# Decoder on 16 batches: keys and values of all contexts computed once ahead, instead of in every batch

## The chip, the cores and the metric

One core of a Trainium2 chip. The metric is the device time of one execution in microseconds; the median of three runs of the kernel before is 3963.97 us (3955.41 to 3964.61).

## The reference

The input `x` is (16, 256, 256): batch, tokens, width. A context of 77 rows of width 256 belongs to each batch. Six blocks follow one another, each with a residual and a norm, all in fp32:

```
x = norm(x + mamba(x))                          # a scan over 16 states per channel
x = norm(x + cross(x, ctx, ctx, mask_q))        # 16 heads of 16; keys and values from ctx
x = norm(x + ffn(x))                            # ternary weights, gelu, 256 -> 1024 -> 256
x = norm(x + causal(x))                         # 16 heads of 64, with its own residual and norm
x = norm(x + perceiver(ctx, x, mask_k))         # 16 heads of 64; keys and values from [norm(x), norm(ctx)]
x = norm(x + quantised_ffn(x))                  # scales are taken over the whole tensor
```

For this change two lines matter. The cross attention needs `ctx @ wk.T + bk` and `ctx @ wv.T`. The perceiver attends from 256 queries to 256 + 77 keys; its context part is `(norm(ctx) * w + b) @ Wk` and `@ Wv`. Neither depends on `x`, and both differ per batch only because the context does.

## The kernel before

The last block needs the maximum over all batches, so there are two phases. In the first the 16 batches run through five *strands*: front (projection, convolution, step sizes), scan, cross (cross attention and the ternary block), causal, and perceiver. A sixth, ahead, prepares weights of the second phase. A strand is a list of steps (`front_steps` ... `ahead_steps`), each with a due time, an engine, a cost, the steps that it follows and the PSUM banks that it takes. `plan` runs all strands of all batches together on five queues: at each point it takes, of the steps that could start on the engine free first, the one of lowest rank (earliest start, plus a handicap of its strand on this engine, less a little for lateness against the strand's begin plus the batch times the period). What comes out is one fixed order of steps per engine; on the chip every engine works through its list in that order and waits on semaphores. So five batches are under way at a time, and one strand's steps stand between those of the others.

A few steps carry the change. In cross, `cT` turns the 77 context rows, `cTx` evicts them, `ck` and `cv` (lines 1041, 1048) compute keys and values, `ckx` adds the bias, `cvx` (line 1196) copies the values into `vpad`, a tile in which each head has 32 columns with the other head's half zero, and `kb` (line 1202) spreads the keys into blocks. In perceiver, `lxa` to `lat` norm and turn the 256 rows of x, `cxa` to `ctx` do it for the context rows (lines 740 and 759 on `x_context`, line 1551), both into `x_kvT`, 333 columns. Then there are eight pairs of heads. For each, SyncE loads three weight blocks of 128 KB (`wl`), `qkv` (lines 1446, 1448, 1452) makes queries over 256 columns, keys over 333 and values in three blocks, `qkvx` (lines 1563, 1564) evicts them, and for each of two query tiles follow: `s` (lines 1464, 1467: two heads on the two halves of the rows, then the mask), `mx`, `ex`, `rc`, `nm`, `turn`, `tcx`, and after the second one `av` and `o`. The causal strand has the same shape without context: its `qkv` is lines 1117 and 1120, its `s` lines 1133 and 1136.

An fp32 matmul stands as two instructions in the profile. The weights of cross attention, c_wq to c_wo, share their tile with the ternary weights and are loaded again in every batch (`lc`, four of 256 KB).

## Time and profile before

| | |
|---|---|
| median of 3 runs | 3963.97 us |
| the profiled execution | 3964.47 us, its span 3962.7 us |
| TensorE matmuls | 3310.1 us busy, 84% of the span |
| TensorE weight loads | 2407.4 us, 61% |
| VectorE | 2720.8 us, 69% |
| ScalarE | 2264.0 us, 57% |
| GpSimd | 2070.7 us, 52% |
| mean granted clock of TensorE | 0.928 |

Busy time of matmuls counts from the issue of one to its modelled end, with those that overlap counted once. The first phase lasts to about 3570 us; the rest is the quantised block. A granted clock of 1 is 2.4 GHz, of 0.5 is 1.2 GHz, and a number between is a stretch with both. In a timeline of TensorE, the start of one group to the start of the next is the time that the group took the queue.

### The profile page before, as it was taken

Reading aid. Unit: us, or ns where it says so; the run is one execution under the profiler, and the core shown is the slowest. Engines: PE = TensorE matmul, PEld = TensorE weight load, DVE = VectorE, ACT = ScalarE, POOL = GpSimd, SP = SyncE. Lnnn points to the kernel's source line nnn. Section 1 sums busy time; section 2 is a strip of 40 time slices with the busy share of each in tenths; the row PEclk is TensorE's granted clock in tenths of the full one; section 3 lists DMA queues with packets and bytes.
Section 4 is the critical chain, followed back from the end, with each engine's and each line's share of the span. In section 5 each row is a group of like instructions: output and inputs, shape, how many; then the busy total and the mean of one; then the engine's idle time right before and its main releaser. Section 6 shows DMA issues by size and latency. Waiting matters only on the chain.

```text
span 3962.7 us, 52058 instructions
## 1 busy us (share of the span) xinstructions
PE 3310.1 (84%) x19044; PEld 2407.4 (61%) x19044; DVE 2720.8 (69%) x3799; ACT 2264.0 (57%) x5134; POOL 2070.7 (52%) x2001
## 2 busy tenths in 40 slices
PE   2157899888889898989898989898989899778978
PEld 1135667666667676767676767676766676553437
DVE  4877777686867777777777777777776742314885
ACT  3335575666666666666666666666666645433652
POOL 1566566566665656574757575756565542110321
PEclk7568999999999999999999999999999999889989
DMA  3012122121212212121212121212121222200002
GB/s 118 0 36 64 55 59 71 55 67 54 68 58 64 62 63 60 53 69 56 67 54 70 46 66 53 73 53 69 57 67 50 75 69 81 75 30 14 0 0 77
DMA packets 304303, 225.88 MB, mean 57 GB/s; under 512 B 25856, under 2 KB 298144, under 8 KB 299440
## 3 DMA queue, kind: packets, MB, share of 16 engines
q1 hardware_dynamic: 304048, 222.55, 18.3%
q8 instruction: 152, 2.49, 0.3%
q14 instruction: 103, 0.84, 0.1%
HBM read 209.90 MB, written 12.58 MB: 56 GB/s over the span
## 4 chain that ended last, share of the span: by engine, by line
PE 62%; DVE 15%; POOL 10%; ACT 5%; issue 5%; DMA 2%; SPq 1%; DVEq 0%; POOLq 0%; ACTq 0%
PE banks L1002 10%; PE banks L1485 5%; PE banks L1117 5%; POOL x_attn L1599 4%; PE banks L1475 4%; PE banks L1452 3%; PE banks L1095 3%; PE banks L1448 3%; PE banks L788 3%; PE banks L1446 3%; PE banks L1716 3%; PE banks L1464 3%; DVE states L958 2%; PE banks L1155 2%; PE banks L1725 2%
## 5 line engine op out<-in xcount | busy, mean ns | idle before, releaser
L1599 POOL TENSOR_SCALAR x_attn<-x_attn,x_stat 128x333 f32<-128x333 f32 x512 | 390.9, 777 | 436.7 <-DVE x_stat L1526 436.5
L958 DVE TENSOR_TENSOR_SCAN states<-decay,states 128x1024 f32<-128x1024 f32 x256 | 615.1, 2415 | 0.8 <-ACT decay L972 0.6
L972 ACT ACTIVATE decay<-dtT,a_neg 128x255 f32<-128x255 f32 x1024 | 443.2, 499 | 116.5 <-DVE states L958 111.3
L952 DVE TENSOR_TENSOR states<-uT,banks 128x1024 f32<-128x1024 f32 x256 | 310.5, 1214 | 172.6 <-POOL y_sum L989 120.4
L1580 ACT ACTIVATE x_attn<-banks 128x768 f32<-128x768 f32 x256 | 207.0, 809 | 375.1 <-PE banks L1475 375.0
L987 POOL TENSOR_TENSOR y_sum<-y_sum,states 128x512 f32<-128x512 f32 x256 | 334.8, 1308 | 160.3 <-DVE states L962 160.2
L1522 DVE TENSOR_REDUCE x_stat<-banks 128x2 f32<-128x666 f32 x256 | 215.9, 843 | 212.4 <-PE banks L1467 209.2
L989 POOL TENSOR_TENSOR y_sum<-y_sum,states 128x512 f32<-128x512 f32 x256 | 350.3, 1369 | 20.1
L1475 PE MATMUL banks<-ident,x_attn 128*128 128x128 f32 x1536 | 228.1, 287 | 128.5 <-POOL x_attn L1599 119.7
L1392 POOL TENSOR_SCALAR a_attn<-a_attn,a_stat 128x128 f32<-128x128 f32 (+1 forms) x512 | 282.9, 571 | 82.9 <-DVE a_stat L1255 82.7
L962 DVE TENSOR_TENSOR states<-states,banks 128x1024 f32<-128x1024 f32 x256 | 304.2, 1201 | 0.0
L1117 PE MATMUL banks<-x3T,a_weight 128*128 128x256 f32 x1024 | 281.4, 423 | 19.0 <-issue 10.3
L1475 PEld LDWEIGHTS banks<-ident,x_attn 128*128 128x128 f32 x1536 | 178.8, 146 | 178.5 <-POOL x_attn L1599 148.3
L1572 ACT ACTIVATE x_attn<-banks,x_stat 128x333 f32<-128x333 f32 x512 | 270.5, 540 | 20.1 <-DVE x_stat L1522 20.1
L1117 PEld LDWEIGHTS banks<-x3T,a_weight 128*128 128x128 f32 x1024 | 203.0, 209 | 69.2 <-issue 42.3
L1485 PE MATMUL banks<-x_attn,x_pair 128*64 128x256 f32 x1536 | 211.0, 413 | 37.1 <-ACT x_attn L1580 36.6
L1348 ACT ACTIVATE a_attn<-banks,a_stat 128x128 f32<-128x128 f32 (+1 forms) x512 | 208.5, 425 | 51.0 <-DVE a_stat L1250 50.9
L1250 DVE TENSOR_REDUCE a_stat<-banks 128x2 f32<-128x256 f32 (+1 forms) x256 | 130.2, 550 | 154.4 <-PE banks L1136 153.1
L1464 PE MATMUL banks<-x_pair 64*128 64x333 f32 x1024 | 213.4, 493 | 19.0 <-ACT x_pair L1564 15.1
L1340 ACT ACTIVATE a_pair<-banks 128x768 f32<-128x768 f32 x128 | 103.9, 812 | 207.5 <-PE banks L1120 207.5
L1376 POOL TENSOR_TENSOR c_attn<-c_attn,l_stat 128x1232 f32<-128x1232 f32 x64 | 149.0, 2330 | 136.1 <-DVE l_stat L1220 129.8
L1563 ACT ACTIVATE x_pair<-banks 128x845 f32<-128x845 f32 x128 | 112.3, 878 | 155.7 <-PE banks L1452 155.7
(256 smaller groups left out, 7753.4 us busy)
## 6 DMA issues: line engine op xcount, KB each, us to landing
cross_w<-w_ternary SPq DMA_DIRECT2D x32, 1024.0 KB, 4.8
a_weight<-a_wq_scaled SPq DMA_DIRECT2D x128, 128.0 KB, 2.5
a_weight<-a_wk SPq DMA_DIRECT2D x128, 128.0 KB, 2.5
a_weight<-a_wv SPq DMA_DIRECT2D x128, 128.0 KB, 2.4
x_weight<-p_wq_scaled SPq DMA_DIRECT2D x128, 128.0 KB, 2.5
x_weight<-p_wk SPq DMA_DIRECT2D x128, 128.0 KB, 2.5
x_weight<-p_wv SPq DMA_DIRECT2D x128, 128.0 KB, 2.4
wo<-a_wo SPq DMA_DIRECT2D x16, 1024.0 KB, 5.9
```

The source lines that it names most:

```text
L952: e.tensor_tensor(state[i], uT[b % 2][:, 2 * i:2 * i + 2, :].unsqueeze(2).to_broadcast([P, 2, 2, T]), each("B"), ALU.mult).then_inc(*S.inc ...
L958: e.tensor_tensor_scan(f, d, f, 0.0, ALU.mult, ALU.add).then_inc(*S.inc(b, s))
L962: e.tensor_tensor(state[i], state[i], each("C"), ALU.mult).then_inc(*S.inc(b, s))
L972: m = e.activation(decay[c // 2][:, c % 2, q, 1:T], dtT[b % 2][:, c, 1:T], ACT.Exp, scale=a_neg[:, c, 2 * n + q:2 * n + q + 1])
L987: e.tensor_tensor(part_of, part_of, state[i][:, :, 0, :], ALU.add).then_inc(*S.inc(b, ("acc", n, i, 0)))
L989: e.tensor_tensor(part_of, part_of, state[i][:, :, 1, :], ALU.add).then_inc(*S.inc(b, s))
L1002: m = e.matmul(bank[:, t * D:(t + 1) * D], lhs[:, c, t * P:(t + 1) * P], w[:, c, :], start=c == 0, stop=c == n - 1)
L1117: e.matmul(bank[:, i * T:(i + 1) * T], w[:, i, c, :], x3T[:, c, :], start=c == 0, stop=c == ND - 1)
L1464: e.matmul(both[:, j, 0:KEYS], sl[o:o + HD, t * P:(t + 1) * P], sl[o:o + HD, x_k0:x_k0 + KEYS], start=True, stop=False)
L1475: m = e.transpose(both[:, j, i * P:(i + 1) * P], x_probs[v % 2][:, j, i * P:(i + 1) * P], ident[:])
L1485: m = e.matmul(bank[o:o + HD, :], sl[:, at + o:at + o + HD], x_probsT[p % 2][:, j, i * T:(i + 1) * T], start=i == 0, stop=i == NK - 1)
L1599: m = e.tensor_scalar(pr, pr, stat[:, 2, j:j + 1], 1.0, ALU.mult, ALU.mult)
```

## The change

The four context tensors are computed once for all 16 batches by a new strand, `keys`, of one "batch", written to DRAM, and loaded per batch.

- `keys` loads all 1232 context rows, turns them (`rT`, `rTx`), computes the cross keys for four batches at a time (`ck`, 308 columns) and the cross values for two (`cv`), norms the rows (`n`), turns them again (`nT`, `nTx` with scale and bias), and for each of eight pairs and four groups of four batches computes the perceiver's keys (308 columns) and values (`xk`), evicts and stores them (`xkx`, `xks`). It uses tiles that the first batches do not need yet, so that some of their steps wait for it: the causal strand's `qkvx` for the stored cross keys, its `o` for the stored cross values, the cross strand's first load of ternary weights for `cv`, the perceiver's first norm and weight loads for the last `xk`, and `x_pads` for all stores.
- In cross, `cT`, `cTx`, `ck`, `cv`, `ckx` and `cvx` go; two loads (`kl`, `vl`) take their place, and `kb` comes earlier. `lc` loads two weights, not four.
- In perceiver, the context's norm, turn and eviction go. `qkv` works on 256 columns throughout, `qkvx` is one eviction of 768 columns. `s` takes 256 columns from the pair and 77 from a *slot*, one of three tiles that `cl` loads (105 KB: keys and values of this batch and pair). A slot is loaded when `av` of the pair three before is done.
- Setup: the zeroing of pads and of `vpad` goes; a zeroing of `a_aT` on GpSimd and of a row tile on VectorE come.
- The planner's numbers (begin, handicaps, EVEN, PERIOD) are other ones.

```diff
 def cross_steps(NF0, H):
-    add(0.6, "cT", PE, 0.3, [Far("cross", "ctxload", 1)], psum=(1, "cTx"))
-    add(1.2, "cTx", SCALAR, 0.31, ["cT"])
+    add(-12, "kl", SYNC, 0.1, [Far("keys", ("cks", 3), 0), Far("cross", "kb", 1)])
+    add(-11, "vl", SYNC, 0.1, [Far("keys", ("cvs", 7), 0), Far("cross", ("av0", 3), 1)])
-    add(2.4, "ck", PE, 0.6, ["cTx"], psum=(1, "ckx"))
-    add(2.6, "cv", PE, 0.9, ["cTx"], psum=(1, "cvx"))
-    add(4.8, "ckx", SCALAR, 0.6, ["ck", "cv"])
-    add(5.6, "cvx", DVE, 0.57, ["cv"])
-    add(6.4, "kb", DVE, 0.81, ["ckx"])
+    add(-4, "kb", DVE, 0.81, ["kl", Far("cross", "wo0", 1)])
...
 def perceiver_steps(NE, NT):
-    S.norm(6.2, "cx", [Far("perceiver", "ctxload", 1)], ["latT"])
-    add(10.3, "ctxT", PE, 0.3, ["cxc"], psum=(1, "ctx"))
-    add(10.9, "ctx", SCALAR, 0.83, ["ctxT"])
...
+        add(t - 8, ("cl", p), SYNC, 0.1, [("av", p - 3) if p > 2 else Far("perceiver", ("av", NE - 3 + p), 1), Far("keys", ("xks", NE - 1, 3), 0)])
-        add(t, ("qkv", p), PE, 3.3, ["lat", "ctx", ("wl", p)], psum=(2, ("qkvx", p)))
-        add(t + 0.5, ("qkvx", p), SCALAR, 1.16, [("qkv", p)] + after)
+        add(t, ("qkv", p), PE, 2.6, ["lat", ("wl", p)], psum=(2, ("qkvx", p)))
+        add(t + 0.5, ("qkvx", p), SCALAR, 0.82, [("qkv", p)] + after)
...
+def key_steps(NE):
+    for i in range(5):
+        add(i, ("rT", i), PE, 0.6, [Far("front", "xp", 0)], psum=(1, ("rTx", i)))
+        add(i + 1, ("rTx", i), SCALAR, 0.6, [("rT", i)])
+        S.norm(6 + 5 * i, ("n", i), [("nc", i - 1) if i else Far("front", "low", 0)], [("rT", i)])
+    for g in range(4):
+        for c in range(2):
+            t = 8 + 3 * g + c
+            add(t, ("ck", g, c), PE, 1.05, [("rTx", 4)], psum=(1, ("ckx", g, c)))
+            add(t + 1, ("ckx", g, c), SCALAR, 0.5, [("ck", g, c)] + ([("cks", g - 2)] if g > 1 else []))
+        add(t + 2, ("cks", g), SYNC, 0.1, [("ckx", g, 1)])
+    for h in range(8):
+        t = 20 + 2 * h
+        add(t, ("cv", h), PE, 1.75, [("rTx", 4)], psum=(1, ("cvx", h)))
+        add(t + 1, ("cvx", h), SCALAR, 1.0, [("cv", h)] + ([("cvs", h - 2)] if h > 1 else []), [("cvx", h, 0)])
+        add(t + 2, ("cvs", h), SYNC, 0.1, [("cvx", h)])
+    for i in range(5):
+        add(38 + i, ("nT", i), PE, 0.6, [("nc", i)], psum=(1, ("nTx", i)))
+        add(39 + i, ("nTx", i), SCALAR, 1.15, [("nT", i), ("cv", 7), ("ck", 3, 1)])
+    add(43, "zero", POOL, 2.0, [("nT", 4)])
+    for p in range(NE):
+        t = 46 + 12 * p
+        add(t - 16, ("wl", p), SYNC, 0.2, [("xk", p - 2, 3)] if p > 1 else [])
+        for g in range(4):
+            n = 4 * p + g
+            add(t + 3 * g, ("xk", p, g), PE, 2.8, [("nTx", 4), ("wl", p)], psum=(2, ("xkx", p, g)))
+            add(t + 3 * g + 3, ("xkx", p, g), SCALAR, 1.15, [("xk", p, g), "zero"] + ([("xks", (n - 3) // 4, (n - 3) % 4)] if n > 2 else []))
+            add(t + 3 * g + 4, ("xks", p, g), SYNC, 0.1, [("xkx", p, g)])
...
-EVEN, PERIOD = 0.0035, 193
+EVEN, PERIOD = 0.0046, 191
-    "perceiver": Lean(426, {PE: 0.01, DVE: 0.32, SCALAR: 0.31, POOL: 1.47}),
+    "perceiver": Lean(410, {PE: 0.01, DVE: 0.33, SCALAR: 0.32, POOL: -0.15}),
+    "keys": Lean(88, {PE: 0.99, DVE: 0.67, SCALAR: 7.26, POOL: 10.79}),
...
 def tensor_perceiver, k == "s":
-                    e.matmul(both[:, j, 0:KEYS], sl[o:o + HD, t * P:(t + 1) * P], sl[o:o + HD, x_k0:x_k0 + KEYS], start=True, stop=False)
+                    e.matmul(both[:, j, 0:T], sl[o:o + HD, t * P:(t + 1) * P], sl[o:o + HD, x_k0:x_k0 + T], start=True, stop=True)
+                for j in range(2):
+                    o = j * HD
+                    e.matmul(both[:, j, T:KEYS], sl[o:o + HD, t * P:(t + 1) * P], slot[o:o + HD, 0:S2], start=True, stop=False)
...
 def tensor_keys, k == "xk":
+                for c in range(ND):
+                    e.matmul(both[:, 0, 0:4 * S2], w[:, 1, c, :], contextT[:, c, of * 4 * S2:(of + 1) * 4 * S2], start=c == 0, stop=c == ND - 1)
+                for i in range(4):
+                    at = (4 * of + i) * S2
+                    for c in range(ND):
+                        m = e.matmul(both[0:S2, 1, i * P:(i + 1) * P], contextT[:, c, at:at + S2], w[:, 2, c, :], start=c == 0, stop=c == ND - 1)
...
 def sync_perceiver
+            elif s[0] == "cl":
+                g.wait_all(pairs_stored)
+                    g.wait_ge(*(X.done(b, ("av", p - 3)) if p >= 3 else X.done(b - 1, ("av", NE - 3 + p))))
+                e.dma_start(slot_of(b, p)[0], pair_dram[b, p]).then_inc(*slot_load[(b * NE + p) % 3].inc())
```

## Rows read from the trace of the kernel before

**Rows 1.** Stretches: length, busy us of PE, PEld, DVE, ACT, POOL; granted clock; DMA.

```profile
100.00:209.00 109.00, 17.17 (x60) 9.95 (x58) 87.02 (x69) 35.91 (x71) 57.81 (x41) 0.55 0.00 0
209.00:317.00 108.00, 66.04 (x274) 49.35 (x274) 83.17 (x98) 47.96 (x89) 59.50 (x33) 0.72 0.15 53
317.00:440.00 123.00, 94.68 (x536) 70.32 (x536) 98.27 (x119) 67.91 (x167) 86.25 (x74) 0.86 0.13 38
2075.00:2177.00 102.00, 84.72 (x528) 62.45 (x528) 78.31 (x91) 67.52 (x165) 74.62 (x70) 0.93 0.24 71
2177.00:2278.00 101.00, 96.22 (x606) 73.17 (x603) 73.25 (x133) 61.35 (x148) 50.89 (x53) 1.00 0.17 52
3263.00:3434.00 171.00, 147.70 (x923) 111.14 (x922) 52.93 (x114) 81.04 (x213) 42.65 (x72) 0.94 0.21 63
```

**Rows 2.** Timeline of VectorE: start, length, line; the perceiver's residual add of three batches.

```profile
643.36 0.69 DVE L1529 TENSOR_TENSOR x<-x,banks 128x512 f32<-128x512 f32 x1 [1.76 <-PE banks L1002]
...
3263.22 0.69 DVE L1529 TENSOR_TENSOR x<-x,banks 128x512 f32<-128x512 f32 x1 [7.21 <-PE banks L1002]
...
3434.31 0.69 DVE L1529 TENSOR_TENSOR x<-x,banks 128x512 f32<-128x512 f32 x1 [12.36 <-PE banks L1002]
```

**Rows 3.** Chain of waits of 643 to 3263 us, shares by line.

```profile
by line: PE banks L1002 12.3%; PE banks L1485 5.8%; PE banks L1117 5.8%; POOL x_attn L1599 5.4%; PE banks L1475 4.6%; issue 4.2%; PE banks L1452 4.0%; PE banks L1095 3.4%; PE banks L1448 3.4%; PE banks L788 3.1%; PE banks L1446 3.1%; PE ban
```

**Rows 4.** Timeline of TensorE at full clock, 2001 to 2024 us: start, length, line.

```profile
2001.83 1.01 PE L1041 MATMUL banks<-c_kvT,cross_w 128*128 128x77 f32 x8
2002.68 1.03 PE L1048 MATMUL banks<-cross_w,c_kvT 128*77 128x256 f32 x4
2003.64 0.87 PE L1155 MATMUL banks<-a_attn,a_pair 128*64 128x256 f32 x8
2004.44 1.99 PE L1117 MATMUL banks<-x3T,a_weight 128*128 128x256 f32 x8
2006.27 1.05 PE L1120 MATMUL banks<-a_weight,x3T 128*128 128x128 f32 x8
2007.25 2.61 PE L1058 MATMUL banks<-c_work,c_kvT 64*128 64x308 f32 x16
...
2010.72 0.93 PE L1133 MATMUL banks<-a_pair 64*128 64x128 f32 x8
2011.57 0.39 PE L1136 MATMUL banks<-causal,ident_bf 128*128 128x256 bf16 x2
...
2019.20 1.13 PE L1446 MATMUL banks<-x_kvT,x_weight 128*128 128x256 f32 x4
2020.17 1.28 PE L1448 MATMUL banks<-x_kvT,x_weight 128*128 128x333 f32 x4
2021.30 1.49 PE L1452 MATMUL banks<-x_weight,x_kvT 128*128 128x128 f32 x12
2022.71 0.83 PE L1464 MATMUL banks<-x_pair 64*128 64x333 f32 x4
2023.38 0.20 PE L1467 MATMUL banks<-bias_rows,ones_bf 64*128 64x77 bf16 x2
2023.51 0.87 PE L1145 MATMUL banks<-ident,a_attn 128*128 128x128 f32 x6
```

**Rows 5.** Groups by form: line, engine, shapes, count, busy us, mean ns.

```profile
L740 DVE BATCH_NORM_STATS2 x_norm_st<-x_context 77x6 f32<-77x256 f32 x16 | 6.6, 413 | 0.0
...
L759 DVE TENSOR_SCALAR x_pair<-x_context,x_norm_mv,x_norm_r 77x256 f32<-77x256 f32 x16 | 7.5, 467 | 1.2 <-POOL x_norm_r L753 1.2
...
L1196 DVE COPY vpad<-banks 77x128 f32<-77x128 f32 x32 | 7.8, 282 | 42.5 <-PE banks L1048 42.5
...
L1563 ACT ACTIVATE x_pair<-banks 128x845 f32<-128x845 f32 x128 | 112.3, 878 | 155.7 <-PE banks L1452 155.7
...
L1564 ACT ACTIVATE x_pair<-banks 77x128 f32<-77x128 f32 x128 | 34.1, 266 | 0.0
```

**Rows 6.** DMA issues: count, KB each, median us from issue to landing.

```profile
a_weight<-a_wk SPq DMA_DIRECT2D x128, 128.0 KB, 2.5
```

More of the change, by code:

```diff
@@ L305, in cross_steps @@
     add(45.2, "xa", DVE, 0.7, ["wo0", "bo"])
-    add(43.5, "lw1", SYNC, 0.2, ["wo0"])
+    add(43.5, "lw1", SYNC, 0.2, ["wo0", Far("keys", ("cv", 7), 0)])
     S.norm(46.8, "ln2", ["xa"])
@@ L656, in decoder_kernel, with attention_tiles @@
         l0_stat = sb(ph1, "l0_stat", [P, NT, 2, H])
-        def attention_tiles(name, pair_columns, turned):
+        def attention_tiles(name, turned):
             aT = sb(ph1, name + "_aT", [P, NE, T])
-            pairs = [sb(ph1, f"{name}_pair{i}", [P, pair_columns]) for i in range(2)]
             attn = sb(ph1, name + "_attn", [P, 4 * PW + 4 * turned])
@@ L704, in scale @@
             return scales[:, n, 2:3], scales[:, n, 3:4]
-        order, place, before = plan((X, A, C, S, R, Q), 8, LEANS, EVEN, PERIOD)
-        psum = Psum(place, before, (R, S, C, A, X, Q))
+        order, place, before = plan((X, A, C, S, R, K, Q), 8, LEANS, EVEN, PERIOD)
+        psum = Psum(place, before, (R, S, C, A, X, K, Q))
         def f_banks():
@@ L1602, in sync_perceiver @@
         def sync_perceiver(e, g, b, s):
[L1603 to L1605 removed]
+            if s == "mload" and b + 1 < B:
+                g.wait_ge(*X.done(b, "mask"))
                 for j in range(2):
@@ new lines, in vector_keys @@
+        def vector_keys(e, g, b, s):
+            k, i = s
+            row = lambda j: context_rows[:, 2 * i + j, :]
+            if k == "na":
+                g.wait_ge(*context_load.at(2))
+                if i:
+                    g.wait_ge(*K.done(0, ("nc", i - 1)))
+                norm_1(e, g, K, 0, of_context(i), x_norm, row, 1e-5, NT)
+            elif k == "nc":
+                g.wait_ge(*K.done(0, ("rT", i)))
+                norm_2(e, g, K, 0, of_context(i), x_norm, row, row, NT)
@@ L1625, in first_phase_over @@
         def first_phase_over(g):
-            for strand in (R, S, C, A, X, Q):
+            for strand in (R, S, C, A, X, K, Q):
                 for marks in strand.marks.values():
@@ L1872, in _ @@
             for strand, b, s in order[PE]:
-                {"front": tensor_front, "scan": tensor_scan, "cross": tensor_cross, "causal": tensor_causal, "perceiver": tensor_perceiver, "ahead": tensor_ahead}[strand](e, g, b, s)
+                {"front": tensor_front, "scan": tensor_scan, "cross": tensor_cross, "causal": tensor_causal, "perceiver": tensor_perceiver, "keys": tensor_keys, "ahead": tensor_ahead}[strand](e, g, b, s)
             for s in F.steps:
@@ L1929, in _ @@
                     m.then_inc(*SD.inc(0, "x_pads"))
-                {"front": vector_front, "scan": vector_scan, "cross": vector_cross, "causal": vector_causal, "perceiver": vector_perceiver, "ahead": vector_ahead}[strand](e, g, b, s)
+                {"front": vector_front, "scan": vector_scan, "cross": vector_cross, "causal": vector_causal, "perceiver": vector_perceiver, "keys": vector_keys, "ahead": vector_ahead}[strand](e, g, b, s)
             for s in F.steps:
@@ L1954, in _ @@
                             *SA.inc(0, ("scaled", i)))
-                {"front": scalar_front, "scan": scalar_scan, "cross": scalar_cross, "causal": scalar_causal, "perceiver": scalar_perceiver, "ahead": scalar_ahead}[strand](e, g, b, s)
+                {"front": scalar_front, "scan": scalar_scan, "cross": scalar_cross, "causal": scalar_causal, "perceiver": scalar_perceiver, "keys": scalar_keys, "ahead": scalar_ahead}[strand](e, g, b, s)
             for s in F.steps:
@@ L1981, in _ @@
                         e.tensor_tensor(setup_w[i], setup_w[i], ternary[i], ALU.add).then_inc(*SG.inc(0, ("ternary", i)))
-                {"front": gpsimd_front, "scan": gpsimd_scan, "cross": gpsimd_cross, "causal": gpsimd_causal, "perceiver": gpsimd_perceiver}[strand](e, g, b, s)
+                {"front": gpsimd_front, "scan": gpsimd_scan, "cross": gpsimd_cross, "causal": gpsimd_causal, "perceiver": gpsimd_perceiver, "keys": gpsimd_keys}[strand](e, g, b, s)
             for s in F.steps:
@@ L2034, in _ @@
                     e.dma_start(w2_dram, setup_w[1].rearrange("p (c n) -> p c n", c=NF0)).then_inc(*ternary_store.inc())
-                {"cross": sync_cross, "causal": sync_causal, "perceiver": sync_perceiver, "ahead": sync_ahead}[strand](e, g, b, s)
+                {"cross": sync_cross, "causal": sync_causal, "perceiver": sync_perceiver, "keys": sync_keys, "ahead": sync_ahead}[strand](e, g, b, s)
             first_phase_over(g)
```

343 lines of the change are left out of this document (222 added, 121 removed).

## Prediction

> **What bounds the kernel now.** I read the stretches first, then the interval between batches, then the chain of waits. The program is a pipeline of five strands over 16 batches, and its end is the moment when the last batch leaves the perceiver strand plus a second phase of some 400 us that the change leaves alone. So I asked what sets the distance between two batches. In the stretches [rows 1] TensorE is nearly idle while the first batch runs its scan (17.17 of 109 us busy, granted clock 0.55), fills up from there (66.04 of 108, 94.68 of 123), and in a period of the steady part it is busy 84.72 of 102 us in the half in which VectorE's work of the front falls, and 96.22 of 101 us in the other. The perceiver's residual add marks a batch's end: from batch 0 at 643.36 to batch 13 at 3263.22 us there are 13 intervals, 201.5 us each [rows 2]. In the next one (to 3434.31) the scans are over: VectorE is busy only 52.93 of 171 us, TensorE still 147.70, and the interval is shorter than before. So over most of a period the matmul queue is what runs out last, with VectorE and GpSimd taking over for the part around a perceiver's start. The chain of waits of 643 to 3263 us agrees: its longest pieces are lines of TensorE [rows 3].
>
> How much of a step on TensorE lies on that chain? Line 1452 (values of the perceiver) has 4.0% of 2620 us, 105 us. It runs 8 times per batch at 1.41 us (from its start to the next group's, 2021.30 to 2022.71 [rows 4]), in 13 batches 147 us: 71% on the chain. Line 1448 (its keys): 3.4%, 89 us, of 13 x 8 x 1.13 = 118 us: 76%. I take 74%.
>
> **What leaves each batch.** All times are from the start of a group to the start of the next one, at full clock [rows 4]. Perceiver projection: 0.97 + 1.13 + 1.41 = 3.51 us for 256 query columns, 333 key columns and three value blocks. Afterwards it has 256, 256 and two blocks, which is exactly the causal strand's projection, lines 1117 and 1120: 1.83 + 0.98 = 2.81 us. Saved 0.70, eight times, 5.6 us. Cross attention loses its keys (line 1041, 0.85) and values (line 1048, 0.96); the four small transposes of the context rows have no row of their own, at most 0.11 each as line 1041's instructions, 0.4 together. In sum 7.8 us.
>
> **What each batch gains on TensorE.** The scores of the perceiver, one group of four instructions over 333 columns (0.67) and the mask (0.13), become four over 256, four over 77 and the mask. The nearest row is the causal score, line 1133: eight instructions on the same halves of the rows, four of 256 and four of 128 columns, 0.85 us. That bounds the new one at 0.85 + 0.13 = 0.98 against 0.80 now; from below it is 0.80, since the columns are the same. I take 0.88, nearer the middle because 77 is less than 128: +0.08, 16 times, +1.3 us (0 to 2.9). Were the eight to run one after another, as line 1446 (0.97 for four) and line 1041 (0.85 for eight, so 0.42 for four), it would be 1.39 + 0.13, +11.5 us per batch; the row of the same form speaks against it. Net 7.8 - 1.3 = 6.5 us per batch, of which 74% on the chain: 4.8.
>
> **The other engines.** VectorE loses the norm of the context (0.41 + 0.47, small pieces beside) and the two copies into vpad (0.56): 1.4 us [rows 5]. ScalarE loses line 1564 (0.27, eight times), 77 of the 845 columns of line 1563 (0.08 of its 0.88, eight times), and the evictions of keys and turned context. Both are mostly off the chain; a context norm stands just where VectorE is the late engine, so I add 0.2. That makes 5.0 us per batch, and over 16 batches **-80 us**.
>
> **The loads that replace it.** Per batch SyncE issues eight loads of 105 KB (128 rows of 820 bytes), one of keys (79 KB) and one of values (158 KB), and two weight loads of 256 KB and two of context go. A weight load of 128 KB lands in 2.5 us [rows 6], and DMA is busy at 0.17 to 0.24 [rows 1], so the transfers themselves cost nothing. Their cover is the third slot: the load for pair p waits for the values product of pair p-3, and a pair takes some 25 us (201.5 / 8), so it has about two pairs of time. Behind that wait SyncE holds the next weight loads; these have a pair of time too. Cost taken: 0; without cover, up to 2.5 us per pair, 16 x 8 x 2.5 = 320 us.
>
> **What the new strand costs.** 32 steps of four instructions of 308 columns (at most 1.13, as line 1448's 333) and sixteen of 128 columns (1.88 at line 1452's rate): 3.0 us each, 96 us. Values of the cross attention, 8 steps of eight instructions at line 1048's 0.24: 15. Its keys, 8 steps at most 1.13: 9. Ten transposing steps: 5. Together 125 us of TensorE, as much as 16 x 7.8 = 125 us that leave: **the work isn't less, it is moved**. The place has room: until 440 us TensorE is idle for 92 + 42 + 28 us in three stretches of rows 1, and before them more. What can make batch 0 later is VectorE, busy 87.02 of the 109 us in which batch 0's scan sets the pace: five norms of two row tiles, twice 0.88 us each [rows 5], 9 us, partly in its 22 idle us. Against it stands a clock of 0.55 and 0.72 in which batch 0's own matmuls run now, and which steadier work should raise. From 209 to 317 us TensorE is busy 66 us; at 0.95 of the clock this would be 50, so up to -16. ScalarE gets 32 x 2 evictions of 0.27 to 0.88 us, beside 73 idle us in the same stretch. Its 44 stores (32 of 420 KB) fall where the DMA share is 0.00 to 0.15: 0. New waits on batch 0's way: SyncE's first load of ternary weights waits for the cross values, with all later loads queued behind it, and ScalarE's first causal evictions wait for the stored cross keys and values, with every later eviction behind them. These steps come before the 96 us of key steps in the strand, while batch 0 leaves the scan only at 209 us: 0 while that order holds, and without it the late or slower case below. I take **+6 us**, between -16 and +10.
>
> **Sum.** The profiled execution took 3964.47 us, half a microsecond above the median of the three runs shown. 3964.5 - 80 + 6 = **3890 us**. Its own range, with 60% to 100% of the 6.5 us on the chain, 0 to 2.9 us for the scores, and -16 to +10 at the start: 3845 to 3930.
>
> **Rivals.**
> - *VectorE sets the period.* For it: 78.31 of 102 us busy in the first half, and GpSimd and VectorE pieces in the chain there. Then only the 1.4 us of VectorE count: -23 + 6, 3947 us. Against it is the interval after 3263 us, in which TensorE stays as busy with VectorE at a third. The Trainium skill, Perfetto Trace Analysis, section Identifying the Most-Contended Engine, says that busy matmul time misjudges TensorE, that its weight loads' share should be looked at, and that the engine with the highest occupancy is the one to optimise. By that rule VectorE (0.77, 0.73) stands above TensorE's weight loads (0.61, 0.72 [rows 1]) and this rival is the forecast. 15%.
> - *The strand comes too late to hide.* Its steps wait for the context, for all of batch 0's projection in the front and for ten evictions, and it shares TensorE's one queue with the first batches. If half of its 125 us falls after 317 us, where TensorE is busy 77 to 97%, that half is paid: 3890 + 62 = 3952. 9%.
> - *Slower: batch 0 waits behind the strand.* Mechanism: queues run in written order, so a step of 3 us ahead of a scan's broadcast or a cross step delays VectorE's scan, and the perceiver's first norm waits for the last key step and its stores. If the whole 125 us went on batch 0's way, at full clock, 3890 - 6 + 125 = 4009. It decides from the point where the first perceiver result (643.36 now) comes more than 80 us later. Against it: from 100 to 209 us TensorE has only 17 us of work, so a key step finds the queue empty most of the time and is over in 3 us. 8%.
> - *Slower: the scores run one after another* (+11.5 per batch on TensorE against 7.8 saved, 74% of it, 16 batches): 3970 + 44 = 4014. 4%.
> - *Slot loads come late:* 0.6 us per pair eats the gain, 16 x 8 x 0.6 = 77: about 3967. 4%.
>
> **How the numbers follow.** The forecast has 60%. A measurement of this kernel can tell about 0.3%, 12 us, from no change. Faster by more: the forecast, the VectorE rival and half of the late strand, 79%. Within: the other half and the slot loads, 9%. Slower: the two slower rivals, 12%. The range that leaves out no more than two in ten goes from 3842 (some more than the forecast's own) up to 3960, which takes in VectorE's rival and the late strand.
>
> **What would show it.** Perceiver projections of about 2.8 us and score groups of 0.8 to 0.98 us; intervals of about 196.5 us between residual adds; the key steps done before the first perceiver's norm, with TensorE's stretch from 100 to 317 us far fuller at a clock nearer 1; the first perceiver result within 10 us of 643. Wrong, if the intervals stay near 201 with TensorE's idle time grown, or if that first result moves out by tens of us.

## The result, and the profile after

The changed kernel took 3896.95 us (median of 4 runs, 3891.41 to 3904.86) against 3963.36 us: ratio 0.9838 [0.9817, 0.986], 66 us faster. Its profiled execution took 3891.41 us, the lowest of the four, with a span of 3889.5 us, 73.2 below that of before. Where these 73 us lie is told by the timeline of VectorE after, the perceiver's residual add of batches 0, 13, 14 and 15 (start, length, line), which answers to [rows 2]:

```profile
656.72 0.69 DVE L1557 TENSOR_TENSOR x<-x,banks 128x512 f32<-128x512 f32 x1 [1.99 <-PE banks L1051]
...
3197.32 0.69 DVE L1557 TENSOR_TENSOR x<-x,banks 128x512 f32<-128x512 f32 x1 [5.58 <-PE banks L1051]
...
3357.68 0.69 DVE L1557 TENSOR_TENSOR x<-x,banks 128x512 f32<-128x512 f32 x1 [12.27 <-PE banks L1051]
...
3493.37 0.69 DVE L1557 TENSOR_TENSOR x<-x,banks 128x512 f32<-128x512 f32 x1 [16.92 <-PE banks L1051]
```

Batch 0 comes 13.4 us later (656.72 against 643.36). The 13 intervals from there take 195.4 us each instead of 201.5: 79.3 us less. The next one takes 160.4 instead of 171.1, the last one 135.7 instead of 132.2 (before's batch 15 came at 3566.5). What follows is unchanged. +13.4 - 79.3 - 10.7 + 3.5 = -73.1.

The stretches of after in the filling of the pipeline (columns as in [rows 1]):

```profile
100.00:209.00 109.00, 76.17 (x414) 60.93 (x415) 88.30 (x80) 60.21 (x135) 59.86 (x42) 0.81 0.33 93
209.00:317.00 108.00, 79.64 (x455) 63.62 (x454) 86.08 (x92) 54.32 (x104) 63.52 (x37) 0.87 0.28 87
317.00:440.00 123.00, 99.33 (x638) 77.91 (x637) 103.39 (x115) 66.55 (x172) 84.87 (x73) 0.97 0.39 83
```

The new strand sits where TensorE was idle: 76.17 us busy instead of 17.17 in the first stretch [rows 1], and the granted clock is 0.81, 0.87 and 0.97 where it was 0.55, 0.72 and 0.86. It is nearer to the 2.4 GHz level of the two, with TensorE busier. The steady part, first before, then after:

```profile
656.00:3196.00 2540.00, 2261.04 (x14052) 1700.58 (x14052) 1871.05 (x2672) 1596.25 (x3892) 1564.10 (x1534) 0.96 0.21 62
```

```profile
656.00:3196.00 2540.00, 2236.28 (x14733) 1732.06 (x14732) 1893.11 (x2683) 1591.24 (x3815) 1661.69 (x1550) 0.96 0.22 66
```

TensorE is busy 89% of the time before and 88% after. Per interval that is 179.4 us (2261.04 / 2540 x 201.5) and 172.1 us: 7.3 us less, of which 6.1 reach the interval. The chain of waits of after, 656 to 3197 us, answers to [rows 3]:

```profile
by line: PE banks L1051 7.1%; PE banks L1147 6.8%; POOL x_attn L1617 5.5%; PE banks L1510 4.7%; issue 4.0%; PE banks L1520 3.0%; DMA cross_w<-w_ternary 3.0%; PE banks L837 3.0%; PE banks L1150 2.9%; POOL y_sum L975 2.7%; DVE states L1007 2.
```

The perceiver's projection lines, 3.4% and 4.0% before, are no longer among the first, and a DMA is on the chain that was not: the load of the cross attention's second ternary weight, called w2 here. The waits of TensorE over 656 to 3196 us (us in total, times, longest) give its size, before and after:

```profile
PE banks L1002 <- DMA cross_w<-w_ternary: 7.0, 13, 1.5
```

```profile
PE banks L1051 <- DMA cross_w<-w_ternary: 68.0, 13, 6.5
```

TensorE is ready for w2's product 5.2 us per batch before its 1 MB has landed; before it was 0.5. TensorE's timeline of after shows the new projection and scores at full clock ([rows 4] before):

```profile
2063.74 1.90 PE L1479 MATMUL banks<-x_room,x_weight 128*128 128x256 f32 x8
2065.47 1.05 PE L1482 MATMUL banks<-x_weight,x_room 128*128 128x128 f32 x8
2067.47 0.70 PE L1496 MATMUL banks<-x_room 64*128 64x256 f32 x4 [0.95 <-issue]
2067.98 0.38 PE L1499 MATMUL banks<-x_room 64*128 64x77 f32 x4
2068.16 0.23 PE L1502 MATMUL banks<-bias_rows,ones_bf 64*128 64x77 bf16 x2
2068.32 0.39 PE L988 MATMUL banks<-bc_split,sel 96*128 96x256 bf16 x2
```

The projection takes 1.73 us from start to start and then 1.05, 2.78 together (forecast 2.81, before 3.51). A score group takes 0.85 us from its start to the next group's (forecast 0.88, before 0.80).

### The profile page after: what moved, and what is told of

Same layout as the page of the kernel before. It is cut to its first block, busy times and chain, and to the rows that moved or that the text cites. A ratio compares the mean times of both kernels' runs of the same rounds, so it can differ in the third digit from the quotient of the medians.

```text
span 3889.5 us, 54255 instructions
## 1 busy us (share of the span) xinstructions
PE 3300.6 (85%) x20076; PEld 2479.0 (64%) x20076; DVE 2714.2 (70%) x3736; ACT 2249.9 (58%) x5029; POOL 2155.9 (55%) x1992
## 4 chain that ended last, share of the span: by engine, by line
PE 47%; DVE 20%; POOL 16%; issue 6%; ACT 5%; DMA 3%; SPq 2%; DVEq 0%; POOLq 0%; ACTq 0%
PE banks L1051 7%; PE banks L1147 5%; POOL x_attn L1617 4%; PE banks L1510 4%; PE banks L1520 3%; PE banks L837 3%; PE banks L1479 3%; PE banks L1877 3%; POOL series L971 2%; PE banks L1150 2%; DVE states L1007 2%; DMA cross_w<-w_ternary 2%; PE banks L1886 2%; PE banks L1163 2%; POOL y_sum L975 2%
## 5 line engine op out<-in xcount | busy, mean ns | idle before, releaser
L1617 POOL TENSOR_SCALAR x_attn<-x_attn,x_stat 128x333 f32<-128x333 f32 x512 | 366.3, 729 | 568.3 <-DVE x_stat L1554 566.9
L1007 DVE TENSOR_TENSOR_SCAN states<-decay,states 128x1024 f32<-128x1024 f32 x256 | 636.3, 2499 | 2.2 <-ACT decay L1021 2.1
L1036 POOL TENSOR_TENSOR y_sum<-y_sum,states 128x512 f32<-128x512 f32 x256 | 338.1, 1321 | 135.7 <-DVE states L1011 135.2
L1410 POOL TENSOR_SCALAR a_attn<-a_attn,a_stat 128x128 f32<-128x128 f32 (+1 forms) x512 | 316.0, 634 | 67.7 <-DVE a_stat L1280 67.6
L1038 POOL TENSOR_TENSOR y_sum<-y_sum,states 128x512 f32<-128x512 f32 x256 | 329.7, 1288 | 20.1
L1479 PE MATMUL banks<-x_room,x_weight 128*128 128x256 f32 x1024 | 260.3, 397 | 4.9 <-ACT a_attn L1365 1.5
L1147 PEld LDWEIGHTS banks<-x3T,a_weight 128*128 128x128 f32 x1024 | 203.9, 210 | 58.9 <-issue 31.2
L1479 PEld LDWEIGHTS banks<-x_room,x_weight 128*128 128x128 f32 x1024 | 189.9, 195 | 62.4 <-issue 38.3
L1520 PE MATMUL banks<-x_attn,x_room 128*64 128x256 f32 x1536 | 205.7, 405 | 12.7 <-ACT x_attn L1600 10.1
L799 POOL TENSOR_TENSOR c_norm_r<-c_norm_t,constants 128x2 f32<-128x2 f32 x48 | 62.8, 1309 | 276.6 <-DVE c_norm_t L793 276.5
L1051 PE MATMUL banks<-cross_w,c_attn 128*128 128x256 f32 x512 | 146.1, 455 | 78.8 <-DMA cross_w<-w_ternary 73.5
```

The source lines that it names most:

```text
L1007: e.tensor_tensor_scan(f, d, f, 0.0, ALU.mult, ALU.add).then_inc(*S.inc(b, s))
L1036: e.tensor_tensor(part_of, part_of, state[i][:, :, 0, :], ALU.add).then_inc(*S.inc(b, ("acc", n, i, 0)))
L1038: e.tensor_tensor(part_of, part_of, state[i][:, :, 1, :], ALU.add).then_inc(*S.inc(b, s))
L1051: m = e.matmul(bank[:, t * D:(t + 1) * D], lhs[:, c, t * P:(t + 1) * P], w[:, c, :], start=c == 0, stop=c == n - 1)
L1147: e.matmul(bank[:, i * T:(i + 1) * T], w[:, i, c, :], x3T[:, c, :], start=c == 0, stop=c == ND - 1)
L1410: m = e.tensor_scalar(pr, pr, stat[:, 2, i:i + 1], 1.0, ALU.mult, ALU.mult)
```

## Experiments: what sets the interval

Two changes to the kernel before, with its order kept: one takes off TensorE about what the change takes off per batch (and some ScalarE with it), the other is meant to take off VectorE what the change takes off there.

```diff
-                    e.matmul(bank[:, x_k0:x_k0 + KEYS], w[:, 1, c, :], x_kvT[:, c, 0:KEYS], start=c == 0, stop=c == ND - 1)
-                for i, at in enumerate((x_v0, x_v0 + P, x_w0)):
+                    e.matmul(bank[:, x_k0:x_k0 + T], w[:, 1, c, :], x_kvT[:, c, 0:T], start=c == 0, stop=c == ND - 1)
+                for i, at in enumerate((x_v0, x_v0 + P)):
...
-                    for c in range(ND):
+                    for c in range(1):
                         m = e.matmul(bank[:, c2 * S2:(c2 + 1) * S2], W["c_wk"][:, c, c2 * P:(c2 + 1) * P], ctxT[:, c, :],
...
```

> The kernel before with its own order of steps, but without most of TensorE's work on the context: the perceiver's keys stop at 256 columns and its third value block is left out (its eviction too), and the cross attention's keys and values take one of two terms. That is 0.70 x 8 + 0.9 = 6.5 us of TensorE per batch, about what the change takes away net, and 2.7 us of ScalarE. The output lacks the context's part. TensorE sets the period: 74% of 6.5 us, 16 times, -77, so 3887 us; at least -45 although the order was planned for the old lengths. VectorE sets it: VectorE's work stays, so -10 at most, 3953 us.

```diff
-                norm_1(e, g, X, b, of("cx"), x_norm, lambda i: x_context[0:S2, :], 1e-5, 1, S2)
+                norm_1(e, g, X, b, of("cx"), x_norm, lambda i: x_context[0:S2, 0:16], 1e-5, 1, S2)
...
-                    m = e.tensor_copy(vpad[:, par::2, par * HD0:(par + 1) * HD0],
+                    m = e.tensor_copy(vpad[:, 0:1, 0:HD0],
...
```

> The kernel before with its own order, but VectorE's context work cut: statistics and norm of the context rows on 16 of 256 columns, and one small copy into vpad for two large ones, some 1.2 us of VectorE less per batch. The output is not the reference's for that part. TensorE sets the period: 0 to -6 us, 3958 to 3964. VectorE sets it: 16 x 1.2 = -19 or more, 3945 us or less.

The first took 3896.73 us, 0.9833 [0.9817, 0.9849]; the second 3960.1, 0.9992 [0.9983, 1.0001]. The second doesn't test what it was made for, since VectorE's work didn't get shorter. The copies into vpad fell from 7.8 to 2.7 us in all and the statistics from 6.6 to 2.6, but the norm on 16 columns took longer than that on 256 (16.1 us in all instead of 7.5, [rows 5]):

```profile
L759 DVE TENSOR_SCALAR x_pair<-x_context,x_norm_mv,x_norm_r 77x16 f32<-77x16 f32 x16 | 16.1, 1008 | 3.7 <-POOL x_norm_r L753 3.0 <-PE banks L995 0.7
```

VectorE is busy for 2720.7 us there and for 2720.8 us before, so 0.9992 says nothing about it. What decides is the first run, over 13 intervals before and then there (columns as in [rows 1]):

```profile
643.36:3263.22 2619.86, 2334.71 (x14526) 1755.10 (x14525) 1912.76 (x2762) 1638.26 (x3991) 1594.42 (x1567) 0.96 0.21 62
```

```profile
634.30:3206.07 2571.77, 2267.40 (x14032) 1718.58 (x14031) 1912.42 (x2762) 1615.39 (x3887) 1593.28 (x1567) 0.95 0.21 63
```

VectorE's work is whole (147.1 us busy per interval in both), and the run still gains 66 us where the expectation allows 10 if VectorE sets the interval. ScalarE lost 1.8 us of busy time per interval with it, half of the 3.7 us that the interval lost, so ScalarE alone can't make the gain; its share was not separated. So the interval follows TensorE's work. Residual adds of batch 0 and 13 with less on TensorE:

```profile
634.30 0.69 DVE L1529 TENSOR_TENSOR x<-x,banks 128x512 f32<-128x512 f32 x1 [1.75 <-PE banks L1002]
...
3206.07 0.69 DVE L1529 TENSOR_TENSOR x<-x,banks 128x512 f32<-128x512 f32 x1 [7.20 <-PE banks L1002]
```

197.8 us each: 3.7 of the 6.5 us taken away reach the interval (57%) when the order stays, and batch 0 gains 9 us. By busy time, as the 6.1 of 7.3 us above are counted, it is 3.7 of 5.2 us (179.6 to 174.4 per interval), 71%, at a granted clock of 0.95 instead of 0.96.

**Work or order.** The diff changes the work and the planner's numbers. Each alone; the diff is that of the kernel before with the new numbers, and the other kernel is the changed one with the reverse:

```diff
-EVEN, PERIOD = 0.0035, 193
+EVEN, PERIOD = 0.0046, 191
-    "perceiver": Lean(426, {PE: 0.01, DVE: 0.32, SCALAR: 0.31, POOL: 1.47}),
+    "perceiver": Lean(410, {PE: 0.01, DVE: 0.33, SCALAR: 0.32, POOL: -0.15}),
...
```

> The kernel before with the changed kernel's numbers for the planner (begin, handicaps, EVEN, PERIOD), all work as before. If the gain comes from the work that moved: no gain from the numbers, between -10 and +50 us, 3953 to 4013, since they were not chosen for these steps. If the gain is the order's: -40 us or more, 3924 or less.

> The changed kernel with the planner's numbers of the kernel before (those of the new strand kept). If the gain comes from the work that moved: at least half of the 66 us stays, 3897 to 3930. If it is the order's: 3950 or more.

The new numbers on the old work took 4007.66 us, 1.0116 [1.0101, 1.0132]: the gain doesn't come from the numbers alone. The old numbers on the new work took 4145.58 us, 1.046 [1.0445, 1.0476], far inside the 3950 or more that stood for the order: it doesn't come from the work alone either. It takes the moved work and an order made for it. The 13 intervals are 205.7 us there, longer than before's 201.5 with less to do per batch; why was not tried. Batch 0's residual add comes at 788.49 us, 145 us later than before. The chain of waits from 100 to 210 us of that run and the stretch from 100 to 209 us say why:

```profile
by line: DMA pair_kv<-x_attn 62.5%; PE banks L1695 11.1%; PE banks L1691 6.4%; ACT x_attn L1755 4.0%; ACT x_attn L1754 3.9%; DVE a_attn L2081 3.0%; DVE x_attn L2083 3.0%; ACT x_attn L2113 1.9%; issue 1.8%; DVE x_attn L2081 1.4%; ACT m_tmp L
```

```profile
100.00:209.00 109.00, 87.12 (x623) 76.46 (x621) 6.10 (x3) 35.59 (x69) 8.90 (x4) 0.92 0.88 147
```

The strand's evictions (L1754, L1755) stand ahead of batch 0's steps in ScalarE's queue and wait for the strand's own stores (pair_kv), three buffers in turn. DMA is busy for 0.88 of this stretch, and VectorE for 6.10 us; before, it ran batch 0's scan in this stretch, 87.02 us [rows 1]. That is the rival "batch 0 waits behind the strand", but by another way than the prediction described: through ScalarE and the stores, which it had put at 0, and not through steps of 3 us in TensorE's queue. Only the new numbers keep it away.

## Experiments: how well the strand is hidden

In the changed kernel the strand's largest part, the products of the perceiver's keys and values (lines 1691 and 1695), done twice and halved:

```diff
+                for again in range(2):
...
```

```diff
-                for c in range(ND):
+                for c in range(1):
...
-                    for c in range(ND):
+                    for c in range(1):
...
```

> The changed kernel with each of the 32 key steps of the new strand computed twice, in the same order of steps: 96 us more of TensorE at full clock. If the strand is hidden in TensorE's idle time at the start: +0 to +25 us (3897 to 3922). If it stands on batch 0's way: +70 to +96, 3967 or more.

> The changed kernel with each of the 32 key steps at one of its two terms, so 48 us less of TensorE at the start; the context's part of the output is wrong by the left out term. Hidden: 0 to -6 us. On batch 0's way: -35 to -48, 3862 or less.

Twice: 3951.34 us, 0.997 [0.9958, 0.9982], 54 us more than the changed kernel. It lies between the two expectations. All of it is at the start; batch 0's residual add comes 59 us later:

```profile
715.72 0.69 DVE L1557 TENSOR_TENSOR x<-x,banks 128x512 f32<-128x512 f32 x1 [1.98 <-PE banks L1051]
```

Half: 3899.24 us, 0.984 [0.9823, 0.9856], the same as the changed kernel. It took less off than planned: 34.8 us on these two lines (106.7 to 71.8), because the granted clock fell with the work, to 0.77, 0.80 and 0.90 in the three stretches from 100 to 440 us where it was 0.81, 0.87 and 0.97. On balance the strand's TensorE work costs nothing as it is; what it would cost at an unchanged clock isn't shown. The room is nearly used up: of 96 us more, about 40 are hidden.

## Experiments: why batch 0 is later

My step put the later start on VectorE's five norms.

```diff
-            row = lambda j: context_rows[:, 2 * i + j, :]
+            row = lambda j: context_rows[:, 2 * i + j, 0:16]
```

> The changed kernel with the five norms of the new strand on 16 of 256 columns, some 7 us of VectorE less at the start; the context isn't normed beyond these columns. If VectorE is what makes batch 0 later (its first perceiver result stands 13.4 us later than before): that result 5 to 9 us earlier and the time -5 to -9 us. If it is TensorE's or ScalarE's queue: within 2 us.

3898.88 us, 0.9836 [0.9821, 0.9851], batch 0 at 667 us: VectorE isn't it. With 7 us of work less on VectorE, batch 0 is even 10 us later than in the profile of the changed kernel, which was the fastest of its four executions; so two single profiles can differ by some 10 us in batch 0's moment for reasons other than the edit. GpSimd's timeline (start, length, line, idle time before) then showed something that had moved. Before:

```profile
47.56 0.40 POOL L1975 PARTITION_ALL_REDUCE a_stat<-a_stat  x1 [41.91 <-DVE a_stat L1911]
49.72 0.38 POOL L1975 PARTITION_ALL_REDUCE a_stat<-a_stat  x1 [1.75 <-DVE a_stat L1911]
65.47 1.04 POOL L919 TENSOR_SCALAR series<-m_tmp 128x1024 f32<-128x1024 f32 x1 [15.37 <-ACT m_tmp L902]
```

After:

```profile
62.23 0.69 POOL L799 TENSOR_TENSOR x_norm_r<-x_norm_t,constants 128x2 f32<-128x2 f32 x1 [56.69 <-DVE x_norm_t L793]
65.13 0.69 POOL L799 TENSOR_TENSOR x_norm_r<-x_norm_t,constants 128x2 f32<-128x2 f32 x1 [2.21 <-DVE x_norm_t L793]
71.42 0.78 POOL L2136 PARTITION_ALL_REDUCE a_stat<-a_stat  x2 [5.59 <-issue]
79.10 1.64 POOL L968 TENSOR_SCALAR series<-m_tmp 128x1024 f32<-128x1024 f32 x1 [6.91 <-issue]
```

Two all-reduces over the partitions (sums for the ternary weights) stood in an idle stretch before. Now two of the strand's norm steps stand ahead of them, so they come at 71.42 us instead of 47.56, and around their 0.78 us GpSimd is away for 5.59 and 6.91 us in which it waits for nothing the profile shows (5.49 to 5.65 and 7.03 to 7.74 us in the three runs with twice the key steps, half of them, and small norms). Batch 0's series, whose input is ready at 66 us, begins 13.6 us later than before. The Trainium skill, GPSIMD Engine Reference, section Instruction dispatch, says that the first call to a freshly loaded GpSimd kernel pays a load of some 6 us that shows as no instruction; the 5.59 us agree with it, though the trace doesn't show that they are such a load, and the 6.91 us on the way back to ordinary instructions are not in it. The run that moves them:

```diff
-                if (strand, b, s) == ("front", 0, "series"):
+                if (strand, b, s) == ("keys", 0, ("nb", 0)):
                     for i in range(2):
                         g.wait_ge(*SD.at(0, ("abs", i)))
                         e.partition_all_reduce(w_stat[i][:, 1:2], w_stat[i][:, 0:1], P, RADD).then_inc(*SG.inc(0, ("all", i)))
```

> The changed kernel with one thing moved: GpSimd's two all-reduces over the partitions (the sums of |w| of the two ternary weights) stand ahead of its first step of the new strand's norms instead of ahead of batch 0's series. All work is kept. In the changed kernel's trace GpSimd begins them at 65.8 us, after the strand's norms of 62.2 and 65.1 us, and batch 0's series, whose input is ready at 66.1 us, begins at 79.1 us; before, they ran at 47.6 to 50.1 us, while GpSimd had nothing to do. Theory A (this is the later start: a fixed wait of GpSimd around the all-reduce, put on batch 0's way by the order): series begins at about 66 us, batch 0's result some 8 to 13 us earlier (about 645 to 650 us), the time 8 to 13 us below the changed kernel. Theory B (the strand's work as such delays batch 0, through TensorE or ScalarE): the series begins earlier but the result of batch 0 stays within 4 us, and so does the time.

The series and the result of batch 0 in that run, GpSimd and then VectorE:

```profile
50.58 0.41 POOL L2136 PARTITION_ALL_REDUCE a_stat<-a_stat  x1 [44.81 <-DVE a_stat L2070]
52.73 0.38 POOL L2136 PARTITION_ALL_REDUCE a_stat<-a_stat  x1 [1.75 <-DVE a_stat L2070]
62.17 0.74 POOL L799 TENSOR_TENSOR x_norm_r<-x_norm_t,constants 128x2 f32<-128x2 f32 x1 [9.05 <-DVE x_norm_t L793]
65.11 0.69 POOL L799 TENSOR_TENSOR x_norm_r<-x_norm_t,constants 128x2 f32<-128x2 f32 x1 [2.20 <-DVE x_norm_t L793]
66.00 1.04 POOL L968 TENSOR_SCALAR series<-m_tmp 128x1024 f32<-128x1024 f32 x1 [0.19 <-ACT m_tmp L951]
```

```profile
656.39 0.69 DVE L1557 TENSOR_TENSOR x<-x,banks 128x512 f32<-128x512 f32 x1 [1.98 <-PE banks L1051]
```

Half of theory A holds. The series starts 13.1 us earlier, batch 0's scan ends 8 us earlier (214 instead of 222), its causal result 4 us earlier (435 instead of 439), and the perceiver's result comes at the same moment. In this pair of executions what the scan gains is given back on the way; but the changed kernel's profile is of its fastest execution and this one of its slowest (3891.10 us), so the pair may understate the gain. The time is 3887.98 us, 0.9806 [0.9793, 0.982]: 9 us less in the median, with an interval that still touches that of the changed kernel, and a profiled span that is the same (3889.1). Whether it gains is not settled by this run. Last, with these all-reduces, the strand's work made small: one term in each of its products (the first lines of the diff stand for four such places), and the norms and most evictions on few columns:

```diff
-                for c in range(ND):
+                for c in range(1):
...
-            row = lambda j: context_rows[:, 2 * i + j, :]
+            row = lambda j: context_rows[:, 2 * i + j, 0:16]
...
-                e.activation(stage_of[:, :, 0:S2], both[:, 0, 0:4 * S2].rearrange("p (b k) -> p b k", b=4), ACT.Copy)
+                e.activation(stage_of[:, 0, 0:8], both[:, 0, 0:8], ACT.Copy)
...
```

> The changed kernel with the earlier all-reduces and a new strand that does little: every product with one of its two terms, the norms on 16 of 256 columns, and ScalarE's evictions of the keys and values of the perceiver and of the cross values on 8 to 32 columns. Its order, its transposes, loads and stores stay. In the changed kernel batch 0's result came at 657 us against 643 before, and the earlier all-reduces, which gave 8 us at batch 0's scan (214 us instead of 222), left it at 656. Theory A (the rest of the later start is the strand's work on TensorE, VectorE and ScalarE): batch 0's result falls to 641 to 648 us and the time is at least 8 us below that with the earlier all-reduces alone (3888): 3872 to 3880. Theory B (it is the order in which the new numbers put the batches' steps): batch 0's result stays at 652 to 662 us, and the time within 5 us of 3888.

3886.9 us, 0.9808 [0.9792, 0.9825], and batch 0 at

```profile
655.30 0.69 DVE L1557 TENSOR_TENSOR x<-x,banks 128x512 f32<-128x512 f32 x1 [1.98 <-PE banks L1051]
```

The numbers are those of theory B, but the run is weaker than its name. It takes 46 of 140 us of the strand off TensorE from 50 to 440 us, a third, since the granted clock fell with the work (0.73 from 100 to 209 us, 0.86 with the all-reduces alone), and all loads and stores stay. So it doesn't by itself clear the strand. The residual add ahead of the perceiver tells more: batch 0's before, after, and with the new numbers on the old work.

```profile
439.48 0.69 DVE L1265 TENSOR_TENSOR x_a<-x_a,a_pair 128x512 f32<-128x512 f32 x1
```

```profile
444.44 0.69 DVE L1290 TENSOR_TENSOR x_a<-x_a,a_pair 128x512 f32<-128x512 f32 x1
```

```profile
418.57 0.69 DVE L1265 TENSOR_TENSOR x_a<-x_a,a_pair 128x512 f32<-128x512 f32 x1
```

Batch 0 is 5.0 us later here, and the other 8.4 of the 13.4 us arise after it, in its perceiver: 212.3 us to the result instead of 203.9 (212.2 to 216.2 in all eight profiles that have the new work and the new numbers, so this part is steady). The strand's last product starts at 354 us, long before. The new numbers, with no strand, stretch the same part to 227.8 us (to 646.38). So an order alone can make the larger part, and the strand's products are over by then; that it is the order, in which batch 0's last steps stand among steps of batches 1 to 3, is argued from this, as no run moved those steps alone. For the smaller part one rival is open besides the all-reduces. The changed kernel's chain of waits runs through the strand's stores (start, length):

```profile
328.38 5.08 DMA pair_kv<-x_attn
...
334.48 10.46 DMA pair_kv<-x_attn
```

ScalarE's evictions wait for them, ahead of batch 0's steps. No run took the stores away.

## Experiments: the new wait for w2

Where the wait comes from is told by the queues of one batch. The load of w2 may leave when the products with the first ternary weight are done. TensorE and then SyncE before:

```profile
2068.27 7.07 PE L1095 MATMUL banks<-c_kvT,cross_w 128*128 128x256 f32 x32
```

```profile
2075.37 0.34 SPq L1410 DMA_DIRECT2D cross_w<-w_ternary  x1
```

After:

```profile
2038.50 7.17 PE L1125 MATMUL banks<-c_kvT,cross_w 128*128 128x256 f32 x32
```

```profile
2045.55 0.36 SPq L1648 DMA_DIRECT2D x_room<-pair_kv  x1
2045.95 0.53 SPq L1641 DMA_DIRECT2D x_weight<-p_wq_scaled  x1
2046.53 0.60 SPq L1641 DMA_DIRECT2D x_weight<-p_wk  x1
2047.17 0.47 SPq L1641 DMA_DIRECT2D x_weight<-p_wv  x1
2047.68 0.47 SPq L1648 DMA_DIRECT2D x_room<-pair_kv  x1
2048.19 0.44 SPq L1437 DMA_DIRECT2D cross_w<-w_ternary  x1
```

Before, the load leaves as the products end (2075.34). After, they end at 2045.67, and the load leaves 2.5 us later, behind two of the new slot loads and three weight loads that SyncE issues one after another. It is so in 12 of the 13 batches from 656 to 3196 us. Of the 4.7 us that the wait grew per batch, 2.35 are this later issue, 1.1 a longer way from the issue to the product's start (5.97 instead of 4.87 us), and 1.2 that TensorE comes to the product sooner. No run put w2's load ahead of the five.

The load of w2 in four parts with a semaphore each, and each waited for only before its two terms:

```diff
-                g.wait_ge(*w2_load.at(b + 1))
...
+                for t in range(NT):
+                    for c in range(NF0):
+                        if c % 2 == 0:
+                            g.wait_ge(*w2_load[c // 2].at(b + 1))
+                        m = e.matmul(bank_of(C, b, "w2")[:, t * D:(t + 1) * D], hidden[:, c, t * P:(t + 1) * P], W["f_w2"][:, c, :],
+                                     start=c == 0, stop=c == NF0 - 1)
...
-                e.dma_start(W["f_w2"], w2_dram).then_inc(*w2_load.inc())
+                for i in range(4):
+                    e.dma_start(W["f_w2"][:, 2 * i:2 * i + 2, :], w2_dram[:, 2 * i:2 * i + 2, :]).then_inc(*w2_load[i].inc())
```

> The changed kernel with the load of the second ternary weight, 1 MB, split into four of 256 KB on four semaphores, each waited for only before the two of eight terms that need it. In the changed kernel TensorE sits idle for 73.5 us in all until this load has landed, before 14.4. If that idle time is on the path and keeps a part of the gain: 16 x 1.5 to 2.5 us, -24 to -40, 3857 to 3873. If other work would take its place anyway: 0 to -8.

3866.36 us (3857.34 to 3870.89), 0.9753 [0.9737, 0.9769], 31 us below the changed kernel. Residual adds of batch 0 and 13, and the wait of TensorE over 656 to 3196 us:

```profile
661.98 0.69 DVE L1564 TENSOR_TENSOR x<-x,banks 128x512 f32<-128x512 f32 x1 [1.98 <-PE banks L1052]
...
3179.18 0.69 DVE L1564 TENSOR_TENSOR x<-x,banks 128x512 f32<-128x512 f32 x1 [5.58 <-PE banks L1052]
```

```profile
PE banks L1136 <- DMA cross_w<-w_ternary: 49.4, 13, 5.6
```

The 13 intervals are 193.6 us instead of 195.4, 23 us together, and the wait is 18.6 us less. A part stays, since the first quarter, too, is issued only when all of the first weight's products are done, and still 2.5 us behind them (2040.42 against 2037.90 us). The profiled spans differ by 22 us (3867.5 against 3889.5); the rest of the 31 is between the profiled runs and the medians.

The same edit on the kernel before:

> The kernel before with the second cross weight's load of 1 MB in four parts, as in the version of the changed kernel that gained 31 us. All work is kept. TensorE waits 7.0 us for this load over 656 to 3196 us in the kernel before and 68.0 in the changed one. Theory A (the wait came with the change's order): the split has little to give here, 0 to 8 us, so 3955 to 3964. Theory B (the split helps by something else than this wait, in either kernel): 20 to 30 us, so 3934 to 3944, and then the gain of the changed kernel is not the taking back of a cost that the change brought.

It took 3978.31 us, 1.0039 [1.0024, 1.0054]: 15 us more, which neither theory expected. The wait that it removes there was 7.0 us. So the gain on the changed kernel comes with the wait that the change brought, and isn't to be had without it. Why before loses by it isn't settled: its intervals are 203.0 us instead of 201.5, and TensorE idles 19.1 us ahead of L1453 for "issue", 1.5 us per batch and 5.7 us in all without the split.

Both repairs in the changed kernel, the diffs of a_early_reduce and a_w2_quarters together:

> The changed kernel with both repairs: the all-reduces ahead of the strand's first norm on GpSimd, and the second cross weight's load of 1 MB in four parts, each waited for only before its two terms. All work is kept. If the two are independent: 31 us from the loads plus what the all-reduces give alone (8 to 13 by theory A, 0 to 4 by theory B): 3853 to 3858 us by A, 3862 to 3866 by B.

3858.5 us (3855.07 to 3859.28), 0.9733 [0.9719, 0.9746]: 105.7 us faster than before, the best version here and just outside the range that theory A gives for two independent gains. The all-reduces' own share, 8 us against the split alone, is again no larger than the two intervals leave open.

## Why the prediction came out right, step by step

The forecast was 3890 us in the profiled execution's own time, which is 3891.41. The sum is right; its terms for the share, the start and the loads are off and cancel.

- **TensorE sets the interval:** shown by the run without 6.5 us of TensorE per batch, 0.9833, which leaves VectorE's work whole. It also took 1.8 us of ScalarE per interval, too little for the 3.7 gained. The run meant to take VectorE's share away didn't, so the 0.2 us added for VectorE was never tested. The VectorE rival falls, and with it, here, the rule of Perfetto Trace Analysis in the Trainium skill that the engine with the highest occupancy is the one to optimise.
- **What leaves and what comes per batch** (net 6.5): projection 2.78 against 2.81, scores +0.05 us each against +0.08, which makes 7.8 + 0.2 - 0.8 = 7.2, and the steady stretch has 7.3. Right, with the scores the mis-sized part.
- **74% of it on the chain, -5.0 per batch:** mis-sized. It was -6.1 per interval, 84% of 7.3. With the order kept it was 57% of the 6.5 us counted, 71% by busy time as the 84% are, so the share read from the chain of waits was no property of the work: it was higher in the new order, although a wait of 5.2 us per batch for w2 was in it already.
- **The start, +6 us, by VectorE:** the size was 13.4 and the reason falls (norms cut: no gain). GpSimd's two all-reduces delay batch 0's scan by 8 us, and my list of queues that steps are moved past left GpSimd out. 8.4 of the 13.4 us arise in batch 0's perceiver, when the strand's products are over, most likely by the order. The stores, which I had at 0, are on the chain for 15.5 us before that; what they cost isn't shown.
- **The clock, up to -16:** it rose (0.55 to 0.81), and batch 0 came later all the same. What the clock gave was not separated.
- **Work moved, not less, and hidden:** right. TensorE spends 138 us on the strand from 60 to 440 us (lines 1663 to 1695 by group: 4.1, 10.8, 16.4, 42.7, 64.0) against 125 forecast; half of its largest part is worth nothing on balance (with the clock that fell), a second copy costs 54 us. I had not said how little room is left.
- **The loads cost 0:** wrong. None of the new loads is named among TensorE's waits of over 5 us in the steady part, but two of them stand ahead of w2's load in SyncE's queue. I had asked what they hold up among the next weight loads and not among the others: w2's load leaves 2.35 us per batch later, and TensorE waits 61 us more for it in the steady part, half of that by this.
- **The tail:** I gave the last two intervals -5.0 each; they were -10.7 and +3.5. Why the last one grew was not tried.
- **The range:** its ends don't follow from what it names. 60% to 100%, 0 to 2.9 us for the scores and -16 to +10 at the start give 3820 to 3924, not 3845 to 3930. The measured time lies in both.

By place: the forecast's 16 x 5.0 puts 5 us of gain ahead of batch 0's result, so with the +6 it should have come at about 644 and came 12 us later than that; the 13 intervals were 14 us better than 13 x 5.0, the last two 3 us worse than 2 x 5.0. That the sum fits is partly luck. "Batch 0 waits behind the strand" didn't come with the kernel's own numbers and came in full, 145 us, with the old ones, through ScalarE and the stores.

## What to carry to other kernels

Work taken off every batch on the engine that sets the interval is worth a large part of its length (57 to 84% here). Find that engine by cutting a little from each candidate with the order kept, since occupancy pointed at the wrong one here, and look in the trace whether the cut made the work shorter: one cut here didn't. When work moves, list every instruction that it now stands ahead of, setup steps included, and every load that now stands behind a new one in its queue: two costs of this change were an all-reduce pushed out of an idle stretch and a weight load held up by new loads while its consumer moved up. A gain at the head of a pipeline may not reach the end: 13 us at 66 us were 8 at 214, 4 at 435 and 0 at 656 in the one pair of executions profiled, while the medians are 9 us apart.

## What was not expected of the hardware

An all-reduce over the partitions on GpSimd is 0.4 us of work and keeps GpSimd from ordinary instructions for 12.5 us around it (5.59 + 6.91) where it has just run some, in each of the five profiles with this order (12.4 to 13.4 us); where it stood idle on both sides nobody waited for that. Splitting a 1 MB load into four with a semaphore each saved 1.8 us per batch in one order and cost 1.5 in another. A norm step of VectorE over 16 columns took 1.01 us on average where the one over 256 took 0.47; why is not shown. And work taken off TensorE at the start came back in part as a lower granted clock (0.81 to 0.77 in the first stretch).
